# A four-stage network on one core: B's parts on 128 partitions, a recurrence in two strands, weight loads moved into a normalisation, identity products during the input load, a deeper output ring

**Profile.** One profiled execution on the slowest core, in us unless ns is written; L12 is line 12 of the kernel. 1 busy time (PEld: TensorE's weight loads), 2 busy tenths in 40 slices (PEclk: granted clock), 3 DMA queues, 4 the chain that ended last, 5 costly groups with the idle time before them and its releaser, 6 DMA issues. The chain is left out here.

```text
span 2647.5 us, 37695 instructions
## 1 busy us (share of the span) xinstructions
PE 2314.0 (87%) x9340; PEld 1130.1 (43%) x9340; DVE 2157.9 (82%) x2101; ACT 1779.2 (67%) x4094; POOL 2073.5 (78%) x1327
## 2 busy tenths in 40 slices
PE   7899998585599999999999999899999999998597
PEld 6566666243344444434444433333333333333543
DVE  4566666605399999999999999999999999998866
ACT  4788888435587778877877766556565566653376
POOL 4455555301399999999999999999999999998389
PEclk7899999696799999999999999999999999999799
DMA  4000000001466666666677777767777777764032
GB/s 68 13 12 10 12 10 9 2 0 23 121 216 225 227 225 228 225 223 228 225 224 227 228 240 253 237 230 242 235 240 231 240 245 236 237 219 168 3 66 62
DMA packets 186406, 421.05 MB, mean 159 GB/s; under 512 B 66548, under 2 KB 87513, under 8 KB 186330
## 3 DMA queue, kind: packets, MB, share of 16 engines
q1 hardware_dynamic: 184794, 416.01, 49.4%
q10 hardware_dynamic: 1536, 4.20, 0.5%
HBM read 387.63 MB, written 24.12 MB: 156 GB/s over the span
## 5 line engine op out<-in xcount | busy, mean ns | idle before, releaser
L1549 POOL TENSOR_TENSOR s_hc<-s_h,s_cc 128x1024 f32<-128x1024 f32 x512 | 1200.7, 2361 | 63.0 <-PE s_py L1312 45.6
L1312 PE MATMUL s_py<-s_hc,ident 128*128 128x512 f32 x2048 | 1018.7, 623 | 8.7 <-DVE s_yo L1594 8.7
L1631 DVE TENSOR_TENSOR_SCAN s_h<-s_dA,s_state,s_pu 128x1024 f32<-128x1024 f32 x330 | 770.5, 2342 | 29.6 <-PE s_pu L1290 6.1
L1312 PEld LDWEIGHTS s_py<-s_hc,ident 128*128 128x128 f32 x2048 | 364.1, 193 | 455.8 <-issue 425.0
L1465 ACT ACTIVATE s_dA<-s_dt,ss_A 128x1024 f32<-128x1024 f32 x352 | 401.8, 1143 | 9.2 <-ACT s_brow L1428 7.7
L1470 ACT ACTIVATE s_pu<-s_dt,ss_A 128x1024 f32<-128x1024 f32 x160 | 178.6, 1116 | 319.7 <-DVE s_h L1631 314.6
L1542 POOL TENSOR_TENSOR s_dbx<-s_dtx,s_bb 128x1024 f32<-128x1024 f32 x160 | 377.7, 2361 | 7.1 <-DMA s_bb<-rows_scratch 7.1
L1607 DVE TENSOR_TENSOR s_pu<-s_pu,s_dtx 128x1024 f32<-128x1024 f32 x288 | 349.8, 1215 | 25.3 <-PE s_pu L1299 25.3
L1631 DVE TENSOR_TENSOR_SCAN s_h<-s_pu,s_state,s_dbx 128x1024 f32<-128x1024 f32 x150 | 350.3, 2335 | 15.6 <-ACT s_pu L1470 14.6
L581 POOL TENSOR_TENSOR ar_ex<-ar_ex,ar_rs 128x512 f32<-128x512 f32 x128 | 133.0, 1039 | 190.6 <-DVE ar_rs L536 190.6
L1299 PE MATMUL s_pu<-s_bcs,ss_sel 48*128 48x512 bf16 x576 | 174.8, 384 | 92.1 <-DVE s_h L1631 92.0
(11 more groups left out here) (269 smaller groups left out, 3702.3 us busy)
## 6 DMA issues: line engine op xcount, KB each, us to landing
s_cc<-rows_scratch SPq DMA_DIRECT2D x512, 512.0 KB, 4.6
s_bb<-rows_scratch SPq DMA_DIRECT2D x160, 512.0 KB, 4.9
s_n<-n_scratch SPq DMA_DIRECT2D x64, 258.0 KB, 5.6
y_scratch<-s_yo SPq DMA_DIRECT2D x16, 512.0 KB, 5.3
s_yf<-y_scratch SPq DMA_DIRECT2D x16, 512.0 KB, 6.6
x_tok<-in_x_dram SPq DMA_DIRECT2D x16, 256.0 KB, 4.6
at_xg<-at_xT SPq DMA_DIRECT2D x64, 64.0 KB, 2.1
n_scratch<-ss_turned SPq DMA_DIRECT2D x32, 128.0 KB, 2.3
```

The costliest lines, as they stand in the source:

```text
L1312: ins = nc.tensor.matmul(p_y[:, hf], lhsT=c.ident[:, :], rhs=hc[:, s % RING, hf], start=(s == 0), stop=(s == U - 1))
L1549: nc.gpsimd.tensor_tensor(hc[:, s % RING, :], h[:, s % RING, :], cc[:, s % C_RING, :], ALU.mult).then_inc(read, 1)
L1631: nc.vector.tensor_tensor_scan(out=flow(h[:, s % RING, :]), data0=flow(decays), data1=flow(inputs), initial=begun, op0=ALU.mult, op1=ALU.a ...
```

**Old kernel.**

- median of 3 runs: 2651.32 us (2651.02 to 2654.09)
- the profiled execution's own time: 2649.26 us
- its span: 2647.5 us
- busy: PE, DVE, ACT, POOL: 87%, 82%, 67%, 78%

**Task.**

```python
# x: (1, 128, 128, 64). Every stage adds its result to x.
x = x + attention(ln(x), ...)          # 128 rows of 128 tokens, 4 heads of 32, softmax with mask and pair bias
t = x.reshape(1, 128 * 128, 64)
t = t + recurrence(ln(t), W, V, gamma, beta)
x = x + two_way_state_space(ln(x), ...)
t = t + experts(ln(t), ...)            # 8 experts, the best 2 of each token

def recurrence(x, W, V, gamma, beta):
    Wx = x @ W.T                       # normalised over all tokens, then * gamma + beta
    def step(y, wx_t):
        y = sigmoid(wx_t + y @ V.T)
        return (y, y)
    return scan(step, 0, Wx)           # one step for each of the 16,384 tokens

def mamba(x, in_w, conv_w, conv_b, x_w, dt_w, dt_b, A_log, D, out_w):   # and once more on the flipped tokens
    xc, z = split(x @ in_w.T)          # 128 channels each
    xc = silu(causal_conv4(xc, conv_w) + conv_b)
    dt, B, C = split(xc @ x_w.T, [4, 4 + 16])
    dt = softplus(dt @ dt_w.T + dt_b)
    # per channel d and state s (128 x 16):
    #   h = exp(dt * -exp(A_log)) * h + dt * B[s] * xc ;  y[d] = sum over s of h * C[s]
    return ((y + xc * D) * silu(z)) @ out_w.T
```

**Patch.**

1. First normalisation: TensorE runs 48 products of the identity with itself before its first transposition, while the input loads.
2. Recurrence: its own weights, and the ten weight arrays of the state-space stage, are loaded by the sync engine inside the recurrence's normalisation; the two blocks that loaded and awaited them no longer do.
3. Recurrence: the 256 columns are cut into two strands of 128, each with its own semaphores and PSUM banks, and the product with W of the step after is made one step ahead. The loops over the steps are unrolled.
4. Recurrence output: the ring between ScalarE, TensorE and VectorE has 4 buffers where it had 2.
5. State-space normalisation: two rows are turned at once to 128 partitions, so there are 64 TensorE transpositions where there were 128 and 16 evacuations where there were 32; the array goes to DRAM in 32 transfers of 64 partitions with 512-byte pieces.
6. State space: selection matrix and B's parts stand on 128 partitions with zeros below row 48, so the product that spreads B contracts 128 rows. GpSimd clears the parts' buffer at the stage's start.

```diff
@@ -109,13 +110,14 @@
     LAGS = 4 if use is not None else 3
     R = CR // halves
     NCH = S // CR
-    GPC = 1 if use is not None else R // GR
+    paired = use is not None or keep is not None
...
             return ctx.enter_context(nc.sbuf_tensor(name + n, shape, F32))
         cen = sb("_cen", [Q, RING, halves, R, D])
-        out = sb("_out", [Q, RING, R if use is None else R // 2, 2, D])
+        out = sb("_out", [Q, RING, R // 2 if paired else R, 2, D])
...
@@ -227,7 +229,7 @@
                     shape = [Q, R, wide, D]
                     rstd = std[:, b, :].rearrange("q (a r z) -> q r a z", a=halves, z=1).to_broadcast(shape)
                     src = cen[:, b, :, :, :].rearrange("q a r d -> q r a d")
-                    dst = (out[:, b, :, 0:wide, :] if use is None else
+                    dst = (out[:, b, :, 0:wide, :] if not paired else
                            out[:, b, :, :, :].rearrange("q p a d -> q (p a) d").rearrange("q r (z d) -> q r z d", z=1))
...
@@ -329,13 +331,19 @@
                 return nc.scalar.activation(xT[:, bass.ds(g * GT, GT)], ps, ACT.Identity, bias=beta[:, :],
                                             scale=gamma[:, :])
+            def wake():
+                flat = pairs[:, 0:Q // HEADS, :].rearrange("p a e -> p (a e)")
+                for _ in range(WAKE):
+                    nc.tensor.matmul(flat, lhsT=c.ident[:, :], rhs=c.ident[:, :], start=True, stop=True)
             def pair(g):
                 for j in range(GR):
                     nc.tensor.matmul(pairs[:, bass.ds((g * GR + j) * 2, 2), :].rearrange("p a e -> p (a e)"),
                                      lhsT=xT[:, bass.ds((g * GR + j) * Q, Q)], rhs=wb[:, :],
                                      start=True, stop=True).then_inc(paired, 1)
             norm_stage(nc, c, "at_n", 1.0 + 1e-5, 1e-5 * 1e-6, evacuate, load=x_in, more_loads=load_weights,
-                       more_sets=set_constants, use=pair)
+                       more_sets=set_constants, before=wake, use=pair)
             pb = bctx.enter_context(nc.sbuf_tensor("at_pb", [Q, HEADS, S], F32))
             psb = bctx.enter_context(nc.psum_tensor("at_psb", [128, HEADS, 128], F32))
...
@@ -676,6 +682,23 @@
         shift = sb("rn_shift", [128, 128])
         gm, bt = sb("rn_gamma", [128, 1]), sb("rn_beta", [128, 1])
         a, cc = sb("rn_a", [128, 1]), sb("rn_c", [128, 1])
+        def load_weights(sp, loaded):
+            k = 0
+            for half in (slice(0, D), slice(D, 2 * D)):
+                for dst, src in ((wd[half, half], W), (vd[half, half], V), (gm[half, :], col_of(gamma)),
+                                 (bt[half, :], col_of(beta))):
+                    sp.dma_start(dst, src).then_inc(loaded, 16)
+                    k += 16
+            return k + later_loads(sp, loaded)
+        def clear_corners(done):
+            for m in (wd, vd):
+                nc.gpsimd.memset(m[0:D, D:2 * D], 0.0).then_inc(done, 1)
+                nc.gpsimd.memset(m[D:2 * D, 0:D], 0.0).then_inc(done, 1)
+            return 4
+        norm_stage(nc, c, "rn_n", 1.0, 1e-5, evacuate, halves=2, more_loads=load_weights, more_sets=clear_corners)
         y0 = sb("rn_y0", [128, HALF])
         yh = sb("rn_yh", [128, HEAD, HALF])
...
-            @block.sync
-            def _(sp):
-                sp.wait_ge(cleared, 4)
-                k = 0
-                for half in (slice(0, D), slice(D, 2 * D)):
-                    for dst, src in ((wd[half, half], W), (vd[half, half], V), (gm[half, :], col_of(gamma)),
-                                     (bt[half, :], col_of(beta))):
-                        sp.dma_start(dst, src).then_inc(loaded, 16)
-                        k += 16
-                sp.wait_ge(loaded, k)
+                pool.wait_ge(cleared, 6)
             @block.tensor
             def _(pe):
-                pe.wait_ge(loaded, 128)
                 nc.tensor.transpose(pt[:, 0:128], wd[:, :], c.ident[:, :])
                 nc.tensor.transpose(pt[:, 128:256], vd[:, :], c.ident[:, :]).then_inc(turned, 1)
...
@@ -793,6 +803,11 @@
                 return nc.tensor.matmul(pu[:, slot, 0:HALF], lhsT=wT[:, :], rhs=at(n, j), start=True, stop=first)
+            strand = [slice(0, HALF // 2), slice(HALF // 2, HALF)]
+            def strand_bank(t, v):
+                return pu[:, (t % 2) * 2 + v, 0:HALF // 2]
...
@@ -806,26 +821,33 @@
...
-                drive(pe, 1, 1)
-                step(1, 1, at(y, 0), summed, stepped)
-                for j in (2, 3):
-                    drive(pe, j, j)
-                    step(j, j, at(y, j - 1), summed, stepped)
-                with pe.Fori(1, L // UN) as i:
-                    for k in range(UN):
-                        j = i * UN + k
-                        drive(pe, k, j)
-                        step(j, k, at(y, j - 1), summed, stepped)
-                pe.wait_ge(stepped, L)
+                def drive_strand(t, v, first=False):
+                    return nc.tensor.matmul(strand_bank(t, v), lhsT=wT[:, :], rhs=n[:, t % L, strand[v]], start=True,
+                                            stop=first)
+                def add_strand(t, v, before):
+                    nc.tensor.matmul(strand_bank(t, v), lhsT=vT[:, :], rhs=before, start=False,
+                                     stop=True).then_inc(summed[v], 1)
+                for v in range(2):
+                    drive_strand(0, v, first=True).then_inc(summed[v], 1)
+                for v in range(2):
+                    drive_strand(1, v)
+                for t in range(1, L):
+                    for v in range(2):
+                        pe.wait_ge(stepped[v], t)
+                        add_strand(t, v, y[:, t - 1, strand[v]])
+                        drive_strand(t + 1, v)
+                for v in range(2):
+                    pe.wait_ge(stepped[v], L)
                 nc.tensor.matmul(pe_end[:, 0:1], lhsT=shift[:, :], rhs=y[:, L - 1, HALF - 1:HALF],
                                  start=True, stop=True).then_inc(shifted, 1)
+                pe.wait_ge(started, 2)
                 for j in range(HEAD):
-                    drive(pe, j % UN, j)
-                    if j == 0:
-                        pe.wait_ge(started, 2)
-                    step(L + j, j % UN, at(yh, j - 1) if j else y0[:, :], summed, stepped)
+                    for v in range(2):
+                        pe.wait_ge(stepped[v], L + j)
+                        add_strand(L + j, v, yh[:, j - 1, strand[v]] if j else y0[:, strand[v]])
+                        if j + 1 < HEAD:
+                            drive_strand(L + j + 1, v)
                 pe.wait_ge(compared, 2)
                 nc.tensor.transpose(pf[0:1, 0:128], worst[:, :], c.ident[:, :]).then_inc(worst_turned, 1)
...
@@ -854,11 +876,11 @@
                 def step(t, slot, out, summed, stepped):
                     act.wait_ge(summed, t + 1)
                     nc.scalar.activation(out, pu[:, slot, 0:HALF], ACT.Sigmoid, bias=cc[:, :]).then_inc(stepped, 1)
-                with act.Fori(0, L // UN) as i:
-                    for k in range(UN):
-                        step(i * UN + k, k, at(y, i * UN + k), summed, stepped)
-                for j in range(HEAD):
-                    step(L + j, j % UN, at(yh, j), summed, stepped)
+                for t in range(L + HEAD):
+                    for v in range(2):
+                        act.wait_ge(summed[v], t + 1)
+                        out = y[:, t, strand[v]] if t < L else yh[:, t - L, strand[v]]
+                        nc.scalar.activation(out, strand_bank(t, v), ACT.Sigmoid, bias=cc[:, :]).then_inc(stepped[v], 1)
                 act.wait_ge(flagged, 1)
                 unmet = nc.scalar.value_load(flag[0:1, 0:1], min_val=0, max_val=1)
...
@@ -896,8 +919,9 @@
...
         with ExitStack() as octx:
-            ring = octx.enter_context(nc.sbuf_tensor("rn_ring", [128, 2, GR, Q], F32))
-            ps = octx.enter_context(nc.psum_tensor("rn_pso", [128, 2, GR, 2, D], F32))
+            DEEP = 4
+            ring = octx.enter_context(nc.sbuf_tensor("rn_ring", [128, DEEP, GR, Q], F32))
...
@@ -907,35 +931,35 @@
             @block.scalar
             def _(act):
                 def group(g, k):
-                    need(act, turned, g - 1)
+                    need(act, turned, g - DEEP + 1)
                     nc.scalar.copy(ring[:, k, :, :].rearrange("p b (c j) -> p (b c) j", j=L),
                                    y[:, :, bass.ds(g * cs, cs)].rearrange("p j c -> p c j")).then_inc(copied, 1)
-                group(0, 0)
-                group(1, 1)
-                with act.Fori(1, groups // 2) as i:
-                    group(2 * i, 0)
-                    group(2 * i + 1, 1)
+                for k in range(DEEP):
+                    group(k, k)
+                with act.Fori(1, groups // DEEP) as i:
+                    for k in range(DEEP):
+                        group(DEEP * i + k, k)
             @block.tensor
...
+class ScanWeights:
```

(114 more changed lines are left out.)

14 lines of the change are left out of this document (2 added, 12 removed).

**Outcome.** Change in run time: -1.5%.

The changed kernel takes 2609.56 us (median of 4; 2607.59 to 2617.35) against 2651.48 us (2651.02 to 2654.09) for the kernel before: ratio 0.9847, 95% interval 0.9817 to 0.9877. The profiled execution took 2608.88 us and has a span of 2607.1 us.

The account below looks back on a forecast made before the run. The prediction took VectorE and GpSimd, busy 94 to 98%, to bound the scan, so gains came from the stages ahead: 7 + 14 + 13 + 4 + 2 = 40 us. It expected 2611 us, between 2592 and 2632.

Parts of the forecast that it names:

- Two strands: Recurrence: one strand's sigmoid and product overlap the other's; a step falls from 1.40 or 1.26 to 1.07 us, gaining 13 us.
- Weights loaded in a normalisation: Recurrence's normalisation: waits of 9.0 and 8.0 us for loads move into it, where there is time; 14 us gained.
- Deeper ring: Recurrence output: a pair of copies takes 2.54 us, 0.48 of it waiting; 8 pairs give 4 us.
- Identity products: First normalisation: if they keep the clock up, 101 matmuls take about 14 us, not 21; 10 us gained, cut to 7.
- the condition of the forecast: First normalisation: the 7 us gain holds if the identity products keep TensorE's clock up.
- Paired turn of the state-space normalisation: State-space normalisation: VectorE paces it, so halved transpositions shorten only its end; 2 us gained.
- B on 128 rows: State-space scan: the 80 added rows of the product spreading B cost nothing, or gain a few us where the clock dips.
- my way to a slower kernel: State-space scan: 128-row weight loads take twice 0.097 us; 576 loads cost 56 us, time near 2667 us; slower 0.04.

**Why the prediction was right in its sum and wrong in four of its terms.**

The forecast was 2611 us, 40 us less than before; 2609.56 us were measured, 42 us less, and the spans differ by 40.4 us. That the sum came out was luck: two terms forecast as gains were losses in the traces, by 13 us together, and two others were too small, by 14 us, so the errors cancelled.

The main cause of the gain is the recurrence in two strands: its 48 steps with their check took 54.9 us instead of 72.7, and with that part alone the kernel took 2631.65 us against 2651.38. Next come the loads in the normalisation (14.4 us), the B products on 128 rows (9.1 us) and the deeper ring (4.5 us). The strands and the B products were also run alone; the sizes of the loads and of the ring are read from the traces only.

- **Two strands: forecast 13 us (its own terms give 13.6), 17.7 in the traces.** The mechanism was right: one strand's sigmoid runs under the other's products, and TensorE sets the pace. The length of a step was mis-sized, at 1.07 us for two shorter sigmoids and doubled weight loads, a figure that was not worked out from a trace. A step took 0.94 us at clock 1.00. TensorE was busy 27.2 of 28 us there, and its eight passes of 128 columns, at starts 0.11 us apart, make up 0.88 us of it: the doubled weight loads ran under the products. The unrolled loops have a share that no run separates, but where the loop was unrolled before as well, a step still went from 1.26 to 0.94 us.
- **Weights loaded in a normalisation: forecast 14 us, 14.4 in the traces** (7.6 and 6.8). Right in mechanism and size. The waits of 9.0 and 8.0 us became waits of 1.4 and 1.2 us, and the normalisation that took in 18 transfers was not longer for them.
- **Deeper ring: forecast 4 us, 4.5 in the traces.** Right: 16 copies of 1.08 us now follow without a gap.
- **Identity products: forecast a gain of 7 us, in the trace 2.3 us lost by the end of attention.** The step that failed is the condition of the forecast, that the products keep the clock up: it was at 0.51 from 36 to 57 us with 48 products and without any. With 24 products it held past 48 us in one trace and fell at 37 us in the next, of the same kernel, whose times were those of the kernel before (2651.64 against 2652.03 us). The price was about right: where the clock held, TensorE did 101 matmuls in 12 us and the stage's last step began 12 us earlier. (That no other engine was near its limit was misread: before 36 us VectorE was busy 17.6 of 18 us.) I had also not worked out the products' length. They run from 7.55 to 20.6 us, and the first chunk is ready at 18 us; the high clock that they bring forward is used up by that delay, and GpSimd, which scales each chunk before TensorE turns it, starts its fourth chunk 1.3 us later, as its buffers come free later. The other 1.0 us is within what five traces with the first stage of the kernel before differ by (attention ended at 461.3 to 466.4 us). With the 48 products alone the kernel took 2656.37 against 2651.38 us, a ratio of 1.0007 (0.9984 to 1.0031), so in the times the loss is too small to tell.
- **Paired turn of the state-space normalisation: forecast a gain of 2 us, 2.0 us lost.** VectorE does pace the normalisation, so that half the transpositions bought nothing, as I had said. The step that failed is the end of the stage: I counted the engines' work there and not the store. With pieces of 512 bytes the last transfer landed 4.4 us after its issue began, where it had been 2.2 us, and the next stage waits for it (8.9 us from the last reciprocal, where it had been 6.8; 6.9 with this part taken back). The issues themselves took 0.62 us instead of 0.45, but that was hidden: the last one began 4.0 us after the last reciprocal, before 4.1. The changed kernel is the only trace with this part, and one of the eight traces with the old store had 8.1 us instead of 6.8 or 6.9, so the 2.0 us are less sure than the longer landing.
- **B on 128 rows: forecast nothing or a few us, 9.1 in the traces.** I held that VectorE and GpSimd, busy 94% of the time, bound the scan, and priced the rows of the product itself. The price was right: a weight load of 128 rows took 98 to 101 ns where that of 48 took 95 to 97, and my way to a slower kernel, a doubled weight load, did not happen. That the scan had nothing to win was wrong. What I did not see, though the trace of before shows it, is the cost of the change between row counts. A 48-row product between 128-row products keeps TensorE from loading the next weights early, 0.1 us on the way in and 0.1 us on the way out. With 128 rows in the products on both sides that is gone: 1.06 us became 0.86, at clock 1.00. (I had allowed for a few us where the clock dips; that is not where they came from.) With this part alone the kernel took 2638.87 against 2651.38 us, a ratio of 0.9947 (0.9923 to 0.997); with 64 rows instead, 2649.51 us and a ratio of 0.9986 (0.9966 to 1.0006). At most 128 pairs x 0.2 = 26 us could be won in the 16 forward chunks, and 7 to 8 reached the span: over 15 of these chunks six traces with 48 or 64 rows have 793 to 796 us and three with 128 rows 785 to 786 us. That VectorE and GpSimd bound the rest is argued from their busy shares.

Where those 7 to 8 us show is VectorE's wait for the B product. The traces name who waited for these products from 750 to 1550 us, in the forward scan (us, times), in the kernel before and in the changed one:

```profile
  DVE s_pu L1607: 17.2, 43
```

```profile
  DVE s_pu L1638: 5.8, 28
```

With only B's rows changed the same count is 5.6 us for 128 rows and 17.8 us for 64. From 1600 to 2400 us, in the backward chunks, it is 2.3 us for the kernel before, where GpSimd is busy 98% of the time; those chunks differed by a few us between the traces of all kernels (811 to 818 us for 15 of them), with no clear order by rows, so what of the 9.1 us lies beyond the forward chunks is not shown to come from the change.

The Trainium skill, page "TensorE: Matmul & The Clock Gate", section "Part 3: Packing small matmuls — row/col tiling", says that TensorE pulls a weight load ahead of running products when it targets row groups that don't conflict or the background weight buffer. The traces agree in part: loads of 128 rows ran under products of 128 rows, 0.43 us apart, and loads of 48 or 64 rows next to them did not, with 0.52 to 0.54 us.

**What to carry to other kernels.**

Where a product of fewer rows stands between full ones on a busy TensorE, fill its operands with zeros up to the neighbours' row count: here the added rows did not lengthen the product (0.23 us from one to the next with 48 rows and with 128), and the change of row count cost 0.2 us for each visit. A chain of small dependent steps on two engines gains from a split into two strands as long as the passes of the slower engine, at their back-to-back pace, are shorter than the chain: 0.88 us of passes against a chain of 1.26 to 1.40 us. And price a part of a change by what ends its stage: fewer transpositions bought nothing where the last transfer, now in smaller pieces and 2 us longer on its way, is what the next stage waits for.

**What the runs showed of the hardware that was not expected.**

- Row count matters by its change and not by its size: 94 to 101 ns for a weight load at 48, 64 or 128 rows, but no early load between 48 or 64 rows and 128. Between the two products of a pair, which have the same rows, the load runs early with 48 rows too (0.23 us from one to the next).
- The clock in two of the normalisations, the first one and that of the experts, differs between executions of one kernel. The first stage lay at 1.00 or at 0.50 after 36 us (its last step begins at 53.5 us in one trace and at 62.0 to 67.5 us in eight), and the experts' stage, 20 us after its start, at 1.00 or 0.56 (197.5 to 199.4 us in six traces and 213 us in three). The times of the kernel before are grouped in the same steps: of 31 executions on one chip 21 lay between 2646 and 2655 us and 10 between 2661 and 2670 us, and on another chip 2 of 7 were at 2634 and 2637 us. That these groups are the two clocks is argued from the size of the steps, and the traces fit it: two of the three with the long experts' stage are executions of 2668 us, of kernels whose medians are 2656 and 2652 us, and in the third the first stage was 12 us shorter. What decides the clock in a stage stays open.
- Differences of a few us in a stage are so told by the traces' stretches and hardly by medians: with the 48 identity products alone, an interval that reaches from 4 us less to 8 us more hides the 1.6 us that GpSimd loses in the trace.
